# The first attention batch is normed and projected inside the last units of the first expert layer, and row statistics are spread over later stretches

## The edit

In expert layer one the tail no longer takes the statistics of every batch. Batch 0's are taken and joined at unit 122 of 128, its rows normed at 123, turned at 125, projected at 126 and 127; GpSimd squares, VectorE sums at 128, and ScalarE takes logarithm and exponential at 130. Batch 1's statistics are taken at the very end of the layer. In attention the other statistics are taken by VectorE in two stretches, the key tiles are zeroed by ScalarE copies instead of VectorE memsets, and the last query turn of batch 0 moves three slots later. Near the end of attention the first eight tiles are joined, rooted and shifted for expert layer two before the block ends. The tiles that batch 0 needs lie where the gathered rows' tiles lay.

```diff
+        def shift_next(dve):
+            dve.wait_ge(S["rstd_made"], 3)
+            tiles = GROUPS_T[0]
+            dve.scalar_tensor_tensor(out=stat[:, 3, tiles], in0=mean[:, tiles], scalar=-1.0, in1=rstd[:, tiles], ...)
...
 # expert layer one, GpSimd, after the last put_rows
+                        if f == 0:
+                            pool.wait_ge(A["vars_made"], 1)
+                            pool.tensor_tensor(rstd[:, 0:TPB], stat[:, 6, 0:TPB], neg_half[:, 0:TPB], ALU.pow)...
+                            pool.wait_ge(A["qkv_kept"], 2)
+                            pool.tensor_tensor(sq..., qk, qk, ALU.mult).then_inc(A["squared"], 1)
 # ScalarE
+                            if f == 0 and n == UNITS - 3:
+                                batch_turned()
+                            if f == 0 and n in (UNITS - 2, UNITS - 1):
+                                batch_projected(n - UNITS + 2)
+                            if f == 0 and n == UNITS + 2:
+                                batch_roots()          # Ln, then Exp with scale -0.5
 # VectorE
+                            if f == 0 and n == UNITS:
+                                batch_squares()        # tensor_reduce of the squares, then scale and epsilon
                             if UNITS - 7 <= n <= UNITS:
                                 add_routed(n - UNITS + 7)
-                            if f == 0 and UNITS - 6 <= n <= UNITS - 1:
-                                remeasure(n - UNITS + 6)
+                            if f == 0 and n == UNITS - 6:
+                                batch_stats()          # 4 bn_stats, join_stats
+                            if f == 0 and n == UNITS - 5:
+                                batch_norm()           # 4 tensor_scalar
                         if f == 0:
-                            for c in range(BEFORE, CHUNKS):
-                                remeasure(c)
+                            for t in range(TPB, 2 * TPB):
+                                dve.bn_stats(st[:, t, :], x[:, t, :]).then_inc(S["rows_measured"], 1)
 # TensorE
+                            if f == 0 and n == UNITS - 3:
+                                batch_turn()           # 4 transposes
+                            if f == 0 and n in (UNITS - 2, UNITS - 1):
+                                batch_project(n - UNITS + 2)   # 2 matmuls each
...
 # attention, order of jobs
-                            add(1 - LEAD if late else u - PERIOD - LEAD, name, 0, *args)
+                            add((4 if (name, *args) == ("turn_q", 3) else 1) - LEAD if late else u - PERIOD - LEAD, name, 0, *args)
 # attention, GpSimd
-                        pool.tensor_tensor(rstd[:, first], stat[:, 6, first], neg_half[:, first], ALU.pow)...
-                        pool.tensor_tensor(rstd[:, rest], stat[:, 6, rest], neg_half[:, rest], ALU.pow)...
+                        norm(0)                        # refine, times gain; then the memsets as before
...
+                            if b == 1:                 # in norm_x, ahead of batch 1's norm
+                                roots(slice(TPB, 2 * TPB), 2)
+                            if b == 1:                 # behind it
+                                roots(slice(2 * TPB, TILES), 3)
...
+                            if (q, c) == (SETS * BATCH - 2, 0):    # in scores
+                                pool.tensor_tensor(rstd[:, tiles], stat[:, 6, tiles], neg_half[:, tiles], ALU.pow)...
 # attention, ScalarE, first
+                        for z in kt:
+                            act.copy(z[:].rearrange("p g s -> p (g s)"), bcast_at(zero[:], 1, NKV * SEQ // DIM))...
 # attention, VectorE
-                        join_stats(dve, mine, slice(0, TPB), A["vars_made"])
-                        join_stats(dve, mine, slice(TPB, TILES), A["vars_made"])
+                        join_stats(dve, mine, slice(TPB, 2 * TPB), A["vars_made"])
+                        measure(range(2 * TPB, 4 * TPB))
-                                for z in kt:
-                                    dve.memset(z[:].bitcast(F32), 0.0).then_inc(A["keys_zeroed"], 1)
+                            if b == 0:                 # behind low_q
+                                measure(range(4 * TPB, TILES))
+                                join_stats(dve, mine, slice(2 * TPB, TILES), A["vars_made"])
+                            if q == SETS * BATCH - 1:  # in turn_y
+                                shift_next(dve)
+                            if b == BATCH - 2:         # in add_out
+                                join_stats(dve, mine, GROUPS_T[0], S["vars_made"])
 # expert layer two starts at norm(0)
-                        join_stats(dve, mine, GROUPS_T[0], S["vars_made"])
-                        shift(0)
+                            join_stats(dve, mine, GROUPS_T[0], S["vars_made"])     # layer one only
+                            shift(0)
```

More of the change, by code:

```diff
@@ L63 @@
 EARLY_T = 8
+GROUPS_T = (slice(0, EARLY_T), slice(EARLY_T, TILES))
 C_ID, C_COS, C_SIN, C_EKEY, C_EOFF, C_T1, C_PART, C_ONCE = 0, 128, 160, 192, 200, 208, 272, 273
@@ L129, in build, with sb @@
     with ExitStack() as ctx:
-        def sb(name, shape, dt=F32, stack=ctx):
-            return stack.enter_context(nc.sbuf_tensor(name, shape, dt))
+        def sb(name, shape, dt=F32, stack=ctx, side="left"):
+            return stack.enter_context(nc.sbuf_tensor(name, shape, dt, side=side))
         def sem(name):
@@ L183, in build @@
         s_xns = [sem(f"xn_stored_{r}") for r in range(XR)]
+        A = {n: sem("a_" + n) for n in (
+            "vars_made", "roots_made_x", "set_up", "keys_zeroed", "xa_made", "xa_turned", "xa_kept", "qkv_made", "qkv_kept", "squared",
+            "ms_made", "logs_made", "roots_made", "rs_made", "rotated", "q_high", "q_low", "kn_made", "v_made",
+            "q_turned", "q_kept", "k_turned", "k_kept",
+            "m_made", "m_reduced", "m_turned", "m_kept", "m_placed", "s_made", "exp_made", "masked", "o_made", "o_kept",
+            "y_turned", "y_made", "y_squared", "yms_made", "yrs_made", "y2_turned", "y2_kept", "p_made", "x_added", "rows_measured",
+            "steps", "pool_steps",
+        )}
         dve_at, pool_at = [0], [0]
+        early, early_mem = {}, ExitStack()
         def refine(mine, dve, y, v, t):
@@ L202, in join_stats @@
             dve.tensor_scalar(s_(6), s_(4), 1.0 / DIM, EPS_LN, ALU.mult, ALU.add).then_inc(ready, 1)
+        def shift_next(dve):
+            dve.wait_ge(S["rstd_made"], 3)
+            tiles = GROUPS_T[0]
+            dve.scalar_tensor_tensor(out=stat[:, 3, tiles], in0=mean[:, tiles], scalar=-1.0, in1=rstd[:, tiles],
+                                     op0=ALU.mult, op1=ALU.mult).then_inc(S["shift_made"], 1)
         def ffn(f):
@@ L226, in ffn @@
                 second = t_("second", [P, 3904])
-                xgt = [[t_(f"xgt{p}{u}", [P, CAP], F32R)[:] for p in ("hi", "lo")] for u in range(2)]
+                gathered = tmp.enter_context(ExitStack())
+                xgt = [[sb(f"xgt{p}{u}_{f}", [P, CAP], F32R, gathered, "right")[:] for p in ("hi", "lo")] for u in range(2)]
+                if f == 0:
+                    gathered.close()
+                    for n, sh in (("xa", [P, TPB, DIM]), ("xat", [P, SEQ]), ("qkv", [P, TPB, QKV]), ("sq", [P, TPB * (NH + NKV), HD]),
+                                  ("ms", [P, 3, TPB * (NH + NKV)])):
+                        early[n] = sb(f"a_{n}", sh, F32, early_mem, "right")
+                    xa, xat, qkv, sq, ms = early.values()
                 eon = [second[:, u * CAP:(u + 1) * CAP].rearrange("p (s d) -> p s d", d=DIM) for u in range(2)]
@@ L268, in ffn @@
                 first_unit = lambda e: SEG * (BEFORE + e)
-                GROUPS_T = (slice(0, EARLY_T), slice(EARLY_T, TILES))
                 def wait_low(eng, n):
@@ L364, in _ @@
                             mine.link(pool.memset(gain20[:, NH:], 1.0))
-                        for i, tiles in enumerate(GROUPS_T):
+                        for i, tiles in tuple(enumerate(GROUPS_T))[f:]:
                             pool.wait_ge(S["vars_made"], 2 * f + i + 1)
@@ L443, in _ @@
                             put_rows(e)
+                        if f == 0:
+                            pool.wait_ge(A["vars_made"], 1)
+                            pool.tensor_tensor(rstd[:, 0:TPB], stat[:, 6, 0:TPB], neg_half[:, 0:TPB], ALU.pow).then_inc(A["roots_made_x"], 1)
+                            pool.wait_ge(A["qkv_kept"], 2)
+                            qk = qkv[:, :, 0:(NH + NKV) * HD].rearrange("p t (h d) -> p t h d", d=HD)
+                            pool.tensor_tensor(sq[:].rearrange("p (t h) d -> p t h d", h=NH + NKV), qk, qk, ALU.mult).then_inc(A["squared"], 1)
                         pool_at[0] = mine.at + mine.k
@@ L523, in high_weights, with batch_turned, batch_projected, batch_roots @@
                                 .then_inc(S["w_high_gu" if part == 0 else "w_high_d"], 1)
+                        def batch_turned():
```

(121 more changed lines are left out.)

## The computation

```python
x = L0_attn_x                                  # 8 batches x 512 rows x 128
x = x + 0.5 * ffn(layernorm(x), ...)           # router, top 2 of 8 experts, and a shared expert
x = x + attn(layernorm(x), w_qkv, w_proj, q_gain)
x = x + 0.5 * ffn(layernorm(x), ...)
# attn: qkv = x @ ternary(w_qkv).T; 16 query heads, 4 key heads of 8;
#       q, k = rms_norm(q), rms_norm(k); rotary; q * gain; causal softmax; ternary projection of rms_norm(y)
# ffn:  eout = (silu(xg @ rg) * (xg @ ru)) @ rd for the routed rows; shared = silu(x @ sg) * (x @ su) @ sd
```

## Baseline

| | |
|---|---|
| median of 3 runs | 1016.25 us (1013.96 to 1016.78) |
| the profiled execution | 1012.76 us, span 1010.8 us |
| busy share: PE, DVE, ACT, POOL | 89%, 69%, 56%, 48% |
| PE busy in 300 to 325 us | 3.54, 0.84, 0.00, 1.09, 2.44 of each 5 us |
| granted PE clock, 270 to 290, 290 to 300 | 1.00, 0.85 |
| granted PE clock, 300 to 335 | 0.50 |
| granted PE clock, 335 to 340, 340 to 345, 345 to 355, 355 on | 0.71, 0.98, 0.50, 1.00 |

### Profiler output for the unedited kernel

The page is one execution under the profiler, slowest core; times in us unless marked ns, Lnnn a source line. Parts: engine busy times, 40 slices in busy tenths (PEclk is TensorE's granted clock), DMA queues, the critical chain, the costliest instruction groups (busy, mean ns, idle before and its releaser), DMA issues. The chain is left out here.

```text
span 1010.8 us, 16131 instructions
## 1 busy us (share of the span) xinstructions
PE 903.6 (89%) x5419; PEld 661.1 (65%) x5419; DVE 700.8 (69%) x1993; ACT 569.6 (56%) x970; POOL 483.8 (48%) x572
## 2 busy tenths in 40 slices
PE   3999999999963898989899999999699999999998
PEld 2677579889832465656565555555366766988985
DVE  5436978887694677777776777685244587688867
ACT  3554246666413377686767676755445522666752
POOL 2381058887224336464545464623335402778750
PEclk9999999999985699999999999999889999999999
DMA  8152111331330000000000000000031420232218
GB/s 244 42 159 54 43 37 47 104 104 41 96 93 0 2 1 3 1 2 2 1 2 2 2 2 1 2 3 2 2 104 60 149 68 14 51 92 83 65 37 252
DMA packets 79889, 52.31 MB, mean 52 GB/s; under 512 B 13632, under 2 KB 72768, under 8 KB 79808
## 3 DMA queue, kind: packets, MB, share of 16 engines
q1 hardware_dynamic: 73216, 39.35, 13.4%
q0 software_dynamic: 5120, 10.82, 3.9%
q10 hardware_dynamic: 1472, 1.12, 0.4%
HBM read 30.82 MB, written 20.19 MB: 50 GB/s over the span
## 5 line engine op out<-in xcount | busy, mean ns | idle before, releaser
L1396 DVE CUSTOM_DVE_ANT_0 a_unread<-ps,a_causal 128x128 bf16<-128x128 f32 (+3 forms) x512 | 231.2, 488 | 100.3 <-PE ps L1486 97.9
L493 ACT ACTIVATE silu<-ps 128x512 f32<-128x512 f32 (+1 forms) x256 | 132.6, 518 | 238.6 <-PE ps L949 238.3
L784 DVE TENSOR_TENSOR h<-ps,silu 128x512 f32<-128x512 f32 (+1 forms) x256 | 150.5, 588 | 143.7 <-ACT silu L493 138.5
L1338 ACT ACTIVATE a_pm<-ps 128x1024 f32<-128x1024 f32 x160 | 164.1, 1026 | 52.2 <-PE ps L1505 49.9
L1486 PE MATMUL ps<-a_kt,a_qt 128*128 128x128 f32 (+3 forms) x512 | 162.8, 377 | 11.0 <-DVE a_negm L1396 7.8
L1267 POOL TENSOR_SCALAR_AFFINE_SELECT a_pm<-a_pm 128x512 f32<-128x512 f32 (+1 forms) x160 | 89.4, 567 | 132.8 <-ACT a_pm L1338 132.8
L398 POOL DMA_INDIRECT first<-xn_rows,gidx x80 | 88.0, 1100 | 132.5 <-DVE gidx L742 109.2
L1486 PEld LDWEIGHTS ps<-a_kt,a_qt 128*128 128x128 f32 x512 | 86.6, 195 | 86.0 <-DVE a_negm L1396 62.7
L1505 PE MATMUL ps<-a_qt,a_kt 128*128 128x128 f32 (+3 forms) x512 | 112.8, 332 | 3.1 <-DMA a_qt<-a_nmt 3.1
L791 DVE TENSOR_TENSOR h_lo<-h,h_hi 128x320 fp32r<-128x320 f32 (+1 forms) x162 | 109.4, 675 | 0.0
L418 POOL DMA_INDIRECT routed_rows<-second,sidx x80 | 81.6, 1020 | 39.1 <-issue 22.5
(11 more groups left out here) (237 smaller groups left out, 1774.4 us busy)
## 6 DMA issues: line engine op xcount, KB each, us to landing
routed_rows<-zero SPq DMA_DIRECT2D x16, 512.0 KB, 5.6
first<-routed_rows SPq DMA_DIRECT2D x20, 256.0 KB, 5.0
xn_rows<-xn SPq DMA_DIRECT2D x16, 256.0 KB, 2.4
wraw<-rg SPq DMA_DIRECT2D x16, 256.0 KB, 3.3
wraw<-ru SPq DMA_DIRECT2D x16, 256.0 KB, 3.5
wraw<-rd SPq DMA_DIRECT2D x16, 256.0 KB, 4.6
wraw<-routed_rows SPq DMA_DIRECT2D x12, 256.0 KB, 4.5
x<-x_in SPq DMA_DIRECT2D x4, 512.0 KB, 9.7
```

The source lines that it names most:

```text
L493: act.activation(s_[:, n % 2, 0:width(n)], ps[:, 2 * (n % 2), 0:width(n)], ACT.Silu).then_inc(S["silu_made"], 1)
L784: dve.tensor_tensor(h_[:, n % SPLITS, 0:w], ps[:, 2 * (n % 2) + 1, 0:w], s_[:, n % 2, 0:w], ALU.mult)\
L1338: act.activation(pm[q % 2][:, c, :], ps[:, bank:bank + 2, :].rearrange("p b c -> p (b c)"), ACT.Exp, scale=SC).then_inc(A["exp_made"], 1)
L1396: last = dve.tensor_tensor_reduce(out=unread[:, m % 2, part], in0=ps[:, BX + m % 2, part], in1=causal[:, SEQ - keys:SEQ], scale=-1.0, scal ...
```

## Measured

Run time went down by 1.6%.

The changed kernel takes 999.61 us (median of 4 runs, 998.02 to 1000.81) where the kernel before takes 1015.64 us (4 runs, 1013.96 to 1016.78). The ratio is 0.9843, 95% interval 0.9820 to 0.9865: between 13.7 and 18.3 us less. The two profiled executions differ by less than the medians do, 1012.76 against 998.73 us, 14.0 us, with spans of 1010.8 and 997.0 us. In the 19 executions of the kernel before with which most of the later kernels were compared, its median was 1013.96 us; against that one the gain would be 14.4 us.

What follows compares the result with a forecast made beforehand. The prediction took the kernel as latency-bound at the change of stage, by batch 0's serial chain. 14.2 us there and 2.8 us at attention's end made 17.0 off 1016.25, 999.3 us, with 994 to 1005 in 8 of 10 cases.

Steps and rivals of the forecast that it cites:

- batch 0's chain: Expert layer's end into attention: all but refining, rotation and key turn moves ahead of the boundary; key turn at 303.5.
- The work left behind the boundary: Start of attention: refining 2.0 and rotation 4.6 us before the key turn, plus 0.8 us of VectorE's join and statistics.
- ScalarE's zeros: Start of attention: zeroing on ScalarE, estimated at 6 us, ends at about the same time as VectorE's join and statistics.
- The boundary: Expert layer one to attention: comes at 296.1, 0.7 us earlier, with VectorE relieved of six batches' statistics.
- the roots: Tail of expert layer one: start on ScalarE behind its copy, with two table loads, and end near 295.7.
- the term for batch 0: From expert layer's end to the first key turn in attention: key turn at 303.5 instead of 317.69, 14.2 us earlier.
- The end of attention: Attention into the next norm: join, root and shift done earlier leave only the 0.3 us boundary, gaining 2.8 us.
- The total: Whole kernel: 17.0 us off 1016.25, giving 999.3 us; faster by over 0.3% at 0.95.
- The rival that was named, a longer stay at 1.2 GHz: Attention's fill: clock at 0.50 for some 35 us more TensorE work eats the gain, about 1018; slower 0.02.

## Afterwards

### Why the prediction was right in its total and wrong in one term

**The main cause: batch 0's chain moved into the tail of expert layer one.** This was forecast, and it is what happened. Before, statistics, root, norm, turn, projection, squares, logarithm and exponential ran one after the other behind the block boundary, and the first key turn started at 317.69 us. After, it starts at 307.45, 10.2 us earlier, and the first row maxima do so by the same 10.2 us (324.79 to 314.58). With this part alone, the end of attention as before, the kernel took 1002.5 us, ratio 0.988, about 12 us less. The statistics that were spread over attention and the later query turn went with it in every kernel and were not tried apart. The trace shows the first of these off the path: the 16 later statistics ended at 311.05, and VectorE then still waited 3.23 us for the first row maxima. The root of 24 columns ended at 316.57 and not ahead of the row maxima, but GpSimd waited for its next work until 327.69.

**The work left behind the boundary: right to 0.1 us.** The forecast was 7.4 us from the first work to the key turn: 2.0 of refining, 0.8 in which VectorE is still at its statistics, and 4.6 of rotation. It measured 7.41. The refining ended at 302.03 and the rotation began at 302.84. ScalarE's zeros, an estimate of 6 us, took 5.50, ended at 305.54 and were through before the rotation ended at 306.27. That they had to leave VectorE is shown by the kernel that kept them there as memsets: its key turn came 13.7 us behind the first work, and it took 1006.1 us.

**The boundary: the step that failed.** The prediction put the boundary at 296.1, 0.7 us earlier than before. It came at 300.0, 3.2 us later, a miss of 3.9 us. Two things stand in its place.
- About 1.4 us is the tail's own length. The prediction let VectorE be relieved and charged TensorE nothing for what it was given. In the trace TensorE's added turn took 0.66 us and its two projections 0.81 us each, and it waited for VectorE twice, 0.70 us for a product that stood behind the added join (and behind a wait of VectorE's for routed rows, 1.03 us instead of 0.15) and 0.43 us for the added norm. It thus came to the last gate-up products 2.3 us later than before; 1.16 us of that it made up, since a wait ahead of the last down products was gone. ScalarE's copy of the result started at 293.49 instead of 291.92, and the roots ended at 297.24 instead of 295.7. VectorE was not relieved at the end either: it waited 1.15 us for GpSimd's squares, had to sum them, and ended at 297.15, 0.7 us later than in the kernel before. Without the next item the first work would have started at 297.5, as it did in the kernel with the squares on VectorE. How the 1.4 us divide among these no run isolates.
- The other 2.5 us is GpSimd. The prediction took the end of a block as free once the engines' work is over (0.3 us). In the changed kernel GpSimd's next work starts 6.89 us behind the end of its last instruction, and the other engines start with it. Before, GpSimd's last instruction of the block was a scattered store at 269.0, and the delay was hidden. The change gave GpSimd the squares, which end at 293.16, so the delay came into the open. With the squares on VectorE attention started at 297.5, and with a memset of 0.10 us added at the end of the kernel before, attention started 6.9 us behind that memset, at 302.5 instead of 296.8, and the time grew by a ratio of 1.0034.

So the term for batch 0 was 14.2 us in the sum and measured 10.2.

**The end of attention: right.** Forecast 2.8 us; from the start of the last statistics to the next norm it fell from 4.04 to 1.20 us. Alone on the kernel before this measured a ratio of 0.9981 (0.9962 to 1.0001), which agrees with 2.8 us and doesn't prove it; the trace does.

**The total.** 17.0 us was forecast, 999.3; the medians give 16.0 us, 999.6. The single profiled executions differ by 14.0 us, and the two terms read from them give 10.2 + 2.8 = 13.0. The close hit of the total is thus partly luck: the traces hold about 3 us less than the forecast had, and the medians' difference, uncertain by 2.3 us either way, came out above the traces'. In a further set of 19 executions the kernel before had a median of 1013.96 us, against which the gain is 14.4 us. Of the small rest, the row maxima's lead of 10.2 us grew to 11.0 by the first output product (362.94 to 351.94) and was 10.0 at the last statistics; the 1 us lost goes with a mean granted clock of 0.83 instead of 1.00 in 690 to 700. At the second boundary the next norm was 12.9 us ahead and the spans differ by 13.8 at the end. In between, TensorE was at the lower clock for some 17 us before (720 to 745) and some 7 after (720 to 730), estimates from the mean granted clocks of 5 us stretches; the kernel with only the new end of attention had some 14 us there. These last readings rest on one execution each, and no run isolates what they are worth.

**The rival that was named, a longer stay at 1.2 GHz, did not come.** It was a fair fear: TensorE stood idle from 294.8 to 307.4, the clock was granted at 0.50 when work resumed, and the kernel would have lost its gain had it stayed there for some 35 us of TensorE work more. But the filling went as before, only earlier: full clock for good came at 355.0 before and at about 344.5 after, 30.2 and 29.9 us behind the first row maxima. Within 290 to 360 TensorE was at the lower clock for about 52 us before and 41 after, estimates from the mean granted clocks of 0.63 and 0.71; in the same stretch it was busy for 37.7 and 46.1 us. The Trainium skill, page "TensorE: Matmul & The Clock Gate", Part 1, says that the throttled state is the default and activity releases it; the traces agree as far as they go, with 0.50 granted in all of 300 to 320 after the idle time and 1.00 in all of 345 to 375, with TensorE busy 3.7 to 5.0 of each 5 us.

### What to carry to other kernels

At a change of stage, write down the serial chain behind the boundary and ask which links need nothing of the stage before beyond their own batch; those can run in its tail even if every engine there looks busy. Then charge the tail: what each engine gets added there, and which engine leaves the block last, since all wait for that one. Check work that used to hide in the removed wait (here the key zeros, 6.3 us); it surfaces when the wait goes.

### What the runs showed of the hardware that was not expected

GpSimd leaves the expert layer's block late. In the changed kernel its next work starts 6.89 us behind the end of its last instruction, the squares of 1.69 us, and the same 6.89 us stand in the kernels with the old end of attention and with the zeros on VectorE. Behind a memset of 0.10 us it was VectorE whose next work started 6.89 us later.

The trace has a record for it. At the end of a block the sequencer of each engine has one DRAIN. In the changed kernel those of VectorE and ScalarE end at 297.2, with the last work of these engines; GpSimd's ends at 299.8, and the engines start into attention at 300.0. The lines below are GpSimd's (POOLq is its sequencer). Behind the count stand least, median and longest duration in ns, then first and last start in us. They are, in this order, the changed kernel, the kernel before, the kernel before with the memset, the changed kernel with the squares on VectorE, and last the attention block of the changed kernel.

```profile
L309 POOLq DRAIN  x1: 8353/8353/8353, 291.4 to 291.4; - x1
L287 POOLq DRAIN  x1: 10955/10955/10955, 264.7 to 264.7; - x1
L288 POOLq DRAIN  x1: 6723/6723/6723, 295.5 to 295.5; - x1
L309 POOLq DRAIN  x1: 7713/7713/7713, 280.6 to 280.6; - x1
L1268 POOLq DRAIN  x1: 1109/1109/1109, 715.1 to 715.1; - x1
```

In the four expert layer blocks it ends at about 299.8, 275.7, 302.3 and 288.4 us, each time 6.6 to 6.7 us behind the end of GpSimd's last instruction (293.16, 269.04, 295.65 and 281.71), be that squares, a scattered store, a memset or a root. So the time is spent before the boundary, in the leaving of the block, and not on code that comes late behind it. Where GpSimd's last work is early, at 269.0 or 281.7, it is hidden. In the attention block, in which GpSimd issues no indirect DMA, the DRAIN ends with the last instruction (716.2 against 716.11), and the next block starts 0.33 us behind VectorE's end.

Whether the indirect DMAs of the expert layer are what brings the 6.6 us was not tried. In this kernel the last instruction of GpSimd in an expert layer's block is to be counted as 7 us longer than it is, if it ends in the last 7 us of the block.
